# Block-sparse attention with a mixture-of-experts layer on 8 cores: a projection product less in each search round, value tiles moved into the first head's maxima

### What is the reference?

```python
def _mra2_full(Q, K, V):                      # 64 (batch, head) pairs, L = 2048, hd = 16, n = 64 blocks of 32
    Qh, Kh, Vh = (Qb.mean(2), Kb.mean(2), Vb.mean(2))
    low = jnp.einsum('bnd,bmd->bnm', Qh, Kh) * SCALE
    row_max = low.max(-1, keepdims=True)
    norm = low - row_max + band[None] * 5000.0
    top_vals, idx = jax.lax.top_k(norm.reshape(Bm, n * n), NUM_BLOCK)      # 256 block pairs of 4096
    hi_mask = (norm >= top_vals[:, -1][:, None, None])
    hi = jnp.einsum('bnqd,bnkd->bnqk', Qs, Ks) * SCALE                     # only the chosen block pairs
    attn = jnp.exp(hi - max_vals[bidx, qblk][..., None])
    ...                                                                    # plus the low-resolution term of the others
Q, K, V = heads(X @ Wq.T + bq), heads(X @ Wk.T + bk), heads(X @ Wv.T + bv)
x = _layernorm(x + attention(x))
x = _layernorm(x + ffn(x))                    # 15 routed experts and a shared one with a causal convolution
```

### What was edited?

Search rounds keep one projection product as filler in rounds 0 to 13 (14 products; two more run ahead of the search), and units are brought out of PSUM in rounds 1, 2, 3, 4, 6, 8, 10, 12 and 14. The 16 value tiles are no longer computed there but in `attend`, one pair of tiles at steps 4, 8, ..., 32, each tile with a third product of one row that adds the bias; ScalarE's copies of them go along, and GpSimd's additions of the bias are gone. Sums of signs and their matrix are in half precision. Behind the search, ScalarE counts and marks what lies above the threshold, and the three vector steps on totals become one. The exclusive-or of the keys runs on 16-bit halves.

```diff
@@ -175,8 +173,11 @@
         UNITS = [("k", cc, oh) for cc in range(KCH) for oh in range(HALVES)] + \
                 [("q", cc, oh) for cc in range(QCH) for oh in range(HALVES)]
         NU = len(UNITS)
-        EARLY, AFTER_MEANS, BEFORE_SEARCH = 6, 8, 8
-        FIRST_UNIT = BEFORE_SEARCH // HALVES - 1
+        EARLY, AFTER_MEANS, BEFORE_SEARCH = 6, 8, 10
+        FIRST_UNIT = 3
+        HALO_AFTER = 6
+        UNIT_AT = {1: 3, 2: 4, 3: 5, 4: 6, 6: 7, 8: 8, 10: 9, 12: 10, 14: 11}
+        PRODUCTS = NU * HALVES - BEFORE_SEARCH
         TIES = ROUNDS * DIGITS
         ENOUGH = PAIRS - 0.5
         LOW_UNIT = 2.0 ** -KEY_HALF
...
@@ -195,7 +196,7 @@
                     sp.dma_start(xt[:, KCH - 1, a], t["xt"][KCH - 1][:, a]).then_inc(xt_in[KCH - 1 + a], 16)
                 sp.dma_start(search[:], t["search"]).then_inc(search_in, 16)
                 sp.dma_start(wv[:], t["wv"]).then_inc(wv_in, 16)
-                sp.dma_start(bv_all[:], t["bv"].to_broadcast([P, D])).then_inc(wv_in, 16)
+                sp.dma_start(bv_row[:], t["bv"]).then_inc(wv_in, 16)
                 for k in range(QCH):
                     sp.dma_start(xq[:, k], t["xq"][k]).then_inc(xq_in[k], 16)
 
...
@@ -258,28 +261,15 @@
                     x = full_k[:, oh, cc * CHUNK:(cc + 1) * CHUNK] if which == "k" else full_q[:, n % 2]
                     pool.wait_ge(x_ready, n + 1)
                     nc.gpsimd.tensor_tensor(parts[:, n % 4, 1], x, parts[:, n % 4, 0], ALU.subtract).then_inc(split, 1)
-
-                pool.wait_ge(vlow_copied, 1)
-                pool.wait_ge(bias_scaled, 1)
-                for i in range(2):
-                    half = slice(i * NBLK, (i + 1) * NBLK)
-                    values = v[half, :, KT + i, 0:HD]
-                    nc.gpsimd.tensor_tensor(values, values, bv_block[half].rearrange("p (h d) -> p h d", h=HEADS),
-                                            ALU.add).then_inc(v_biased, 1)
-                    pool.wait_ge(v_biased, i + 1)
+                    if n == HALO_AFTER:
+
+                        pool.wait_ge(halo_copied, 1)
+                        for a in range(HALVES):
+                            nc.gpsimd.tensor_tensor(
+                                halo_bd[:, a], small[:, C_HEAD + a * HEADS:C_HEAD + (a + 1) * HEADS].unsqueeze(1).to_broadcast([P, HALO, HEADS]),
+                                halo_q[:, a].unsqueeze(2).to_broadcast([P, HALO, HEADS]), ALU.mult).then_inc(halo_bd_ready, 1)
 
                 pool.wait_ge(split, NU)
-                pool.wait_ge(halo_copied, 1)
-                for oh in range(HALVES):
-                    nc.gpsimd.tensor_tensor(
-                        halo_bd[:, oh], small[:, C_HEAD + oh * HEADS:C_HEAD + (oh + 1) * HEADS].unsqueeze(1).to_broadcast([P, HALO, HEADS]),
-                        halo_q[:, oh].unsqueeze(2).to_broadcast([P, HALO, HEADS]), ALU.mult).then_inc(halo_bd_ready, 1)
-
-                for j in range(KT):
-                    pool.wait_ge(v_packed, j // 2 + 1)
-                    values = v[:, :, j, 0:HD]
-                    nc.gpsimd.tensor_tensor(values, values, bv_all[:].rearrange("p (h d) -> p h d", h=HEADS), ALU.add).then_inc(v_biased, 1)
-                pool.wait_ge(v_biased, 2 + KT)
                 pool.wait_ge(halo_bd_ready, HALVES)
 
             @block.scalar
...
@@ -346,18 +336,13 @@
                                                     bias=bias_s[:, 0, oh:oh + 1], scale=SCALE * Q_UNIT)
                     last.then_inc(halo_copied, 1)
 
-                def pack(j):
-
-                    act.wait_ge(v_ready, j + 1)
-                    nc.scalar.activation(v[:, :, 2 * j:2 * j + 2, 0:HD].rearrange("p h j d -> p j h d"),
-                                         ps_v[:, j % 2].rearrange("p (j h d) -> p j h d", j=2, h=HEADS), ACT.Copy).then_inc(v_packed, 1)
-
                 def signs_of(r):
 
                     act.wait_ge(limits_ready, r + 1)
                     x = key_high if r < ROUNDS // 2 else norm[:]
-                    nc.scalar.activation(signed[:], x, ACT.Sign, bias=limits[:, DIGITS - 1:DIGITS], scale=-1.0,
-                                         accum_out=signs[:, 0:1]).then_inc(signs_counted, 1)
+                    with nc.allow_low_precision(reason="sums of signs are whole numbers of at most 512"):
+                        nc.scalar.activation(signed[:], x, ACT.Sign, bias=limits[:, DIGITS - 1:DIGITS], scale=-1.0 if r < ROUNDS else 1.0,
+                                             accum_out=signs[:, 0:1]).then_inc(signs_counted, 1)
 
                 for n in range(FIRST_UNIT):
                     unit(n)
...
@@ -369,25 +354,22 @@
                     signs_of(r)
                     if r == 0:
                         nc.scalar.activation(work[:], key_low, ACT.Copy, scale=LOW_UNIT)
+                        nc.scalar.activation(ge[:], key_high, ACT.Copy)
+                    if r in UNIT_AT:
+                        unit(UNIT_AT[r])
+                    if r == 4:
+                        halo()
+                    if r == 5:
                         block_values()
                         own_maxima()
-                    elif r < NU - FIRST_UNIT:
-                        unit(FIRST_UNIT + r - 1)
-                    elif r == NU - FIRST_UNIT:
-                        halo()
-                        unit(NU - 1)
-                        act.wait_ge(wv_in, 16 * 2)
-                        nc.scalar.activation(bv_block[:], bv_all[:], ACT.Copy, scale=float(BLK)).then_inc(bias_scaled, 1)
-                    else:
-                        pack(r - (NU - FIRST_UNIT) - 1)
-                for j in range(ROUNDS - (NU - FIRST_UNIT) - 1, KT // 2):
-                    pack(j)
+                signs_of(ROUNDS)
+                act.wait_ge(signs_counted, ROUNDS + 1)
+                nc.scalar.activation(ge[:], signed[:], ACT.Relu).then_inc(above_ready, 1)
                 act.wait_ge(scores_ready, 1)
                 nc.scalar.activation(hs[:], ps_qk[:, 0], ACT.Copy, scale=1.0 / SCORE_UNIT).then_inc(scores_copied, 1)
                 act.wait_ge(expanded, 1)
                 load_masks(act, qa, em, 0, 0, range(KCH // 2, KCH), mask_at[0])
                 act.wait_ge(scores_copied, 1)
-                act.wait_ge(v_packed, KT // 2)
 
             @block.vector
             def _(dve):
...
@@ -441,10 +423,11 @@
                 flips = tie_rank[:].bitcast(I32)
                 step(nc.vector.tensor_scalar(flips, key, 31, 1, ALU.arith_shift_right, ALU.logical_shift_right))
                 dve.wait_ge(adders_ready, 1)
-                step(nc.vector.tensor_tensor(key, key, flips, ALU.bitwise_xor))
+                key16, flips16 = norm[:].bitcast(I16), tie_rank[:].bitcast(I16)
+                step(nc.vector.tensor_tensor(key16, key16, flips16, ALU.bitwise_xor))
                 dve.sem_inc(limits_ready, 1)
 
-                totals = ps_m[:, 1, 0:TIES + 3]
+                totals = ps_m[:, 1, 0:TIES + 1]
                 for r in range(ROUNDS):
                     x = key_high if r < ROUNDS // 2 else norm[:]
                     unit = 4.0 ** (ROUNDS // 2 - 1 - r % (ROUNDS // 2)) * (1.0 if r < ROUNDS // 2 else LOW_UNIT)
...
@@ -460,22 +443,22 @@
                     elif r < ROUNDS - 1:
                         step(nc.vector.tensor_scalar(H, C, limits[:, 0:1], -0.5, ALU.add, ALU.add))
                         dve.wait_ge(signs_counted, 2)
-                        step(nc.vector.scalar_tensor_tensor(norm[:], key_high, H, work[:], ALU.subtract, ALU.add))
+                        step(nc.vector.scalar_tensor_tensor(norm[:], ge[:], H, work[:], ALU.subtract, ALU.add))
                         nc.vector.tensor_copy(limits[:], first_low[:]).then_inc(limits_ready, 1)
                         dve.wait_ge(limits_ready, r + 2)
 
 
                 step(nc.vector.tensor_scalar(TH, C, LOW_UNIT, limits[:, 0:1], ALU.mult, ALU.add))
-                step(nc.vector.tensor_scalar(V, TH, -LOW_UNIT / 2, None, ALU.add))
-                nc.vector.tensor_scalar(ge[:], norm[:], V, 0.0, ALU.is_ge, ALU.add, accum_out=NGE)
+                nc.vector.tensor_scalar(V, TH, -LOW_UNIT / 2, None, ALU.add)
+                nc.vector.tensor_scalar(limits[:, DIGITS - 1:DIGITS], TH, -1.0, LOW_UNIT, ALU.mult, ALU.add).then_inc(limits_ready, 1)
+                dve.wait_ge(limits_ready, ROUNDS + 1)
                 nc.vector.tensor_scalar(work[:], norm[:], V, 0.0, ALU.is_equal, ALU.add, accum_out=NEQ).then_inc(counted, 1)
                 dve.wait_ge(counted, ROUNDS + 1)
                 step(nc.vector.tensor_tensor_scan(tie_rank[:], work[:], work[:], 0.0, ALU.add, ALU.max))
                 dve.wait_ge(totalled, ROUNDS + 1)
-                step(nc.vector.tensor_scalar(NEED, totals[:, TIES:TIES + 1], -1.0, float(PAIRS), ALU.mult, ALU.add))
-                step(nc.vector.tensor_tensor(NEED, NEED, totals[:, TIES + 1:TIES + 2], ALU.add))
-                step(nc.vector.tensor_tensor(NEED, NEED, totals[:, TIES + 2:TIES + 3], ALU.subtract))
```

(122 more changed lines are left out.)

11 lines of the change are left out of this document (6 added, 5 removed).

### Where does the old version spend its time?

The page is one execution under the profiler, slowest core; times in us unless marked ns, Lnnn a source line. Parts: engine busy times, 40 slices in busy tenths (PEclk is TensorE's granted clock), DMA queues, the critical chain, the costliest instruction groups (busy, mean ns, idle before and its releaser), DMA issues. The chain is left out here.

```text
span 598.0 us, 12320 instructions; the slowest of 8 cores (584.9 to 598.0 us)
## 1 busy us (share of the span) xinstructions
PE 558.1 (93%) x4626; PEld 231.1 (39%) x4626; DVE 479.1 (80%) x804; ACT 392.5 (66%) x773; POOL 217.3 (36%) x288
## 2 busy tenths in 40 slices
PE   4799968899999999999999999999969899999994
PEld 1556841122323232323232323233325566566562
DVE  2656789989999999999999999995245976886565
ACT  1556320179999999999998999999774265252232
POOL 9225441201532554245424542454400333222330
PEclk9868795579999999999999999999998999999998
DMA  7422931035568555855586558652110000001001
GB/s 222 134 72 95 136 66 33 8 59 80 94 99 128 79 98 98 128 86 97 102 135 85 103 104 135 88 89 51 37 27 23 0 1 2 0 1 37 2 0 36
DMA packets 35314, 42.89 MB, mean 72 GB/s; under 512 B 8307, under 2 KB 25845, under 8 KB 35254
## 3 DMA queue, kind: packets, MB, share of 16 engines
q1 hardware_dynamic: 34614, 41.46, 37.9%
q10 hardware_dynamic: 640, 0.64, 0.4%
HBM read 33.02 MB, written 6.56 MB: 66 GB/s over the span
## 5 line engine op out<-in xcount | busy, mean ns | idle before, releaser
L981 DVE TENSOR_REDUCE mx<-s 128x1 f32<-128x1024 f32 x256 | 296.9, 1217 | 11.5 <-PE s L1116 9.9
L958 ACT ACTIVATE pt<-s 128x512 f32<-128x512 f32 x512 | 272.8, 600 | 28.7 <-PE s L1132 26.0
L1116 PE MATMUL s<-ka,qa 64*128 64x512 f16 x512 | 170.0, 408 | 5.8 <-DVE mx L981 2.9
L1156 PE MATMUL acc<-pt,v 128*32 128x256 f32 x2048 | 164.7, 394 | 0.9
L1132 PE MATMUL s<-qa,ka 64*128 64x512 f16 x512 | 161.4, 387 | 1.1 <-issue 0.7
L1156 PEld LDWEIGHTS acc<-pt,v 128*32 128x32 f32 x2048 | 40.9, 108 | 101.2 <-ACT pt L958 64.3
L1132 PEld LDWEIGHTS s<-qa,ka 64*128 64x128 f16 x512 | 35.3, 93 | 104.2 <-ACT pt L958 79.8
L1802 PE MATMUL gu<-x_hi,gu_w 128*128 128x512 f16 x232 | 73.6, 378 | 0.0
L1379 POOL TENSOR_TENSOR h_lo<-hh,h_hi 128x512 f16<-128x512 f32 x31 | 35.9, 1160 | 98.9 <-ACT h_hi L1431 98.9
L1470 ACT ACTIVATE sg<-gu 128x512 f32<-128x512 f32 x31 | 18.5, 596 | 72.6 <-PE gu L1802 68.7
L869 POOL TENSOR_TENSOR mb<-mfull,down 128x8 f16<-128x8 f32 x16 | 3.6, 223 | 159.7 <-DVE mfull L985 159.7
(11 more groups left out here) (284 smaller groups left out, 658.3 us busy)
## 6 DMA issues: line engine op xcount, KB each, us to landing
qa<-s_q SPq DMA_DIRECT2D x96, 128.0 KB, 4.4
ka<-s_k SPq DMA_DIRECT2D x96, 64.0 KB, 4.5
qa<-em SPq DMA_DIRECT2D x134, 16.0 KB, 1.8
s_k<-parts SPq DMA_DIRECT2D x8, 256.0 KB, 2.1
s_wide<-em SPq DMA_DIRECT2D x15, 128.0 KB, 5.1
qa<-s_wide SPq DMA_DIRECT2D x30, 64.0 KB, 4.3
gu_w<-in_gate SPq DMA_DIRECT2D x15, 128.0 KB, 4.2
gu_w<-in_up SPq DMA_DIRECT2D x15, 128.0 KB, 4.1
```

The costliest lines, as they stand in the source:

```text
L958: nc.scalar.activation(pt[:, tile % PTS], s2[:, entry % RINGS], ACT.Exp, scale=1.0 / SCORE_UNIT).then_inc(s2_free, 1)
L981: nc.vector.reduce_max(mx[:, h % TINY, tq, half:half + 1], s1[:, entry % 2].rearrange("p a k -> p (a k)"), AX_X).then_inc(s1_free, 1)
L1116: mm = nc.tensor.matmul(s1[:, entry % 2, w % 2], qa[0:ROWS, h % 2, kc, tq * P:(tq + 1) * P], ka[0:ROWS, h % 2, kc * CHUNK:(kc + 1) * CHUNK ...
L1156: last = nc.tensor.matmul(acc[i * VW:(i + 1) * VW, h % 2], v[:, h, k], probs, start=(k == 0), stop=(k == KT - 1))
```

### How long did it take before?

| what | value |
|---|---|
| time, median of 3 runs | 594.02 us (593.61 to 596.46) |
| the profiled execution's own time | 599.81 us |
| its span on the slowest core (core 6) | 598.0 us |
| busy in the span: TensorE, VectorE, ScalarE, GpSimd | 93%, 80%, 66%, 36% |
| granted TensorE clock, mean of core 6 | 0.934 |
| granted clock from 25.5 to 42.3 us, 42.3 to 52.9, 52.9 to 76.0 | 0.59, 1.00, 0.70 |
| granted clock from 76 to 87 us, 92 to 112, 112 to 135, 135 to 160 | 1.00, 0.50, 0.68, 1.00 |
| share of DMA time in use from 65 to 75 us | 1.04 to 1.07 |
| first maxima product of head 0 / first exponential's product | 90.25 us / 116.66 us |
| first operation of the first search round | 27.22 us |
| eight value records (one pair of tiles) at granted clock 1.00 | 1.97 us (76.35 us, L578) |

### Did it help?

The kernel now needs 8.2% more time.

The kernel went from 594.31 us (median of 4 runs) to 643.71 us: slower by 49.4 us, ratio 1.0823, 95% interval [1.0788, 1.0859]. One of the four runs took 682.35 us, with the cores of one die at a lower granted clock; the ratio and its interval leave it out. The profiled execution's slowest core had a span of 641.6 us at a mean granted TensorE clock of 0.890, against 598.0 us and 0.934 before.

What follows compares the result with a forecast made beforehand. TensorE was to become the bound in head 0's maxima, where the values are paid again. Terms: -4 (earlier maxima) + 19 (values) - 2 (fuller clock), given as about 12 us slower, 606 us; range 597 to 613.

Steps and rivals of the forecast that it cites:

- The step that failed: Value pairs in head 0's maxima: clock starts at half, rises after 10 to 14 us of dense work; 19 us more.
- nearly two stretches at half: Of eight stretches of maxima with a value pair, nearly two run at half clock: 10 + 9 = 19 us more.
- The size of four steps: Head 0's maxima with a value pair: TensorE bounds each of eight stretches, 3.85 us at full clock or 7.5 at half.
- the search: Search rounds fall from 3.3 to 2.2 to 2.5 us; with the masking behind it, minus 15 us at its end.
- what the search hands on: Last unit leaves in round 14, operand loads start near 68.5 us, maxima at 86 instead of 90.25 us: minus 4 us.
- The return at the exponentials: Where exponentials begin, a fuller clock may return 2 us.
- The sum: Whole kernel: -4 + 19 - 2, given as about 12 us slower, 606 us.

Runs made afterwards that it cites:

- the first two runs: Kernel after with the value tiles left out: 596.72 us; kernel after with the bias product over 128 rows instead of one: 609.45 us.

### Why was the prediction right on the direction and wrong on the size?

The forecast was 606 us and slower; the kernel took 643.7 us, 49.4 us more than before. Below, "the stretch" is the time from head 0's first maxima product to its first exponential's product, in which the eight pairs of value tiles now lie, and "four steps" are the steps from one pair to the next.

**The main cause.** The value tiles came into head 0's maxima with a bias product over one row behind each tile. Each change of row count there, between 64-row maxima, 128-row values and the one-row bias, leaves a weight load exposed: it begins only together with its own product, and not while the products before it run. TensorE's granted clock then stayed at 0.50 (1.2 GHz) for the whole stretch of 72.8 us, 63 us of it with records end to end, on all eight cores. With the bias product over 128 rows, the same number of products and columns, the clock rose 6 to 9 us after the stretch's beginning and the kernel took 609.5 us: 34.3 us less. With the bias over 64 rows, which leaves the loads exposed, it stayed at half (647.6 us); over 128 rows with 127 zero weights it rose (613.8 us); and with one wide one-row product for each pair, which leaves three changes of row count in four steps and not five, it rose as well (612.4 us), 8 to 10 us after the stretch's beginning on seven cores and 18 us on one. So exposed loads and not the count of working rows kept it down. Whether their number decides or the time lost at them stays open.

**The step that failed.** The forecast said that the clock, at half when the values begin, would rise after 10 to 14 us of dense work, as earlier in the trace, "so nearly two stretches at half" of the eight: 19 us were forecast for the values, 46.4 us came on every core, since all eight ran at half. In the kernel before, on the core that was read, the clock rose after 14 us in the search's value rounds (from 55 to 69 us), where products over 128 rows follow each other, and 10 us after the first exponential's product. In the value rounds the weight loads (timeline, start us, us) touch or overlap:

```profile
58.75 0.76 PEld L621 LDWEIGHTS ps_m<-signs,minus_half 128*128 128x128 f32 x2
59.39 0.55 PEld L622 LDWEIGHTS ps_m<-signs,minus_half 128*128 128x128 f32 x2
59.67 0.29 PEld L624 LDWEIGHTS ps_m<-cnt,adders 128*128 128x128 f16 x1
59.89 3.06 PEld L578 LDWEIGHTS ps_v<-wv,gu_w 128*128 128x128 f32 x8
```

The value stretch looked as dense by its busy share (63.15 of 63.15 us) and was not of that kind: each of its loads at a change of row count began 0.65 us or more after the end of the load before it, together with its own product. For products without exposed loads the forecast's rule held, even with room: with the bias over 128 rows the clock rose after 6 to 9 us and the stretch was 39 to 40.3 us, 13 to 14 us more than the 26.4 us before, where 19 us had been forecast.

**The size of four steps.** Forecast at 7.5 us at half clock and 3.85 us at full. Measured with one-row products: 8.12 us at half, 4.34 us at full (once dense products ahead of the stretch had brought the clock up); with 128 rows 3.75 us at full. The bias product was taken to cost what a value product of as many columns costs; the exposed loads were missing from the term, 0.6 us in every four steps at full clock.

**What was right: the search.** It was said that a round would fall to 2.2 to 2.5 us, bound by VectorE. It takes 2.2 to 2.3 us, all but two, and the search ends at 66.2 us and not 80.0 us on the core that was slowest before. But that core was not typical: over the cores the end moved from 73.2 to 64.6 us by the median, 8.6 us and not the 14 us forecast, as other cores had the full clock in more of the search (0.79 to 0.89 on four of them from 26 to 42 us, where the core that the forecast was read from had 0.57; from 53 to 76 us the seven others had 0.93 to 1.00 and that core 0.70).

**Right in its cause, wrong in its size and sign: what the search hands on.** It was said that most of the gain is lost because the last unit leaves PSUM in round 14, its store holds the operand loads back to about 68.5 us, the mask rows queue behind them, and the maxima start at 86 us and not 90.25 us: 4 us earlier. The cause was right: on the slowest core of the kernel after the operand loads begin at 68.0 us, and the mask, ready at 72.8 us, is issued on SyncE's queue at 81.9 us. But the 68.5 us came out by luck: from the start of the last unit's round to the loads the kernel before took 6.0 us (54.87 to 60.83 us) and not the 8 us put in, and round 14 began at 62.3 us and not at 60.5 us. The mask rows were put at 5 us from the end of the loads' issue; it took 8.5 us (80.49 to 88.96 us), as they wait in full DMA engines too: 4.2 to 5.6 us from issue to landing on the eight cores, 2.0 to 2.2 us before. And 90.25 us was the start on the slowest core alone. There the maxima now start at 88.8 us, 1.4 us earlier than before, but by the median of the cores at 87.6 us where they started at 83.4 us: 4.2 us later. With the value tiles left out altogether the kernel took 596.7 us, 1.0029 [0.9999, 1.0059] times the time before: the rest of the change is worth nothing that was measured.

**The return at the exponentials.** 2 us were forecast to come back from a fuller clock when the exponentials begin. The clock rose 7 to 10 us after the first exponential's product both before and after, so none of it came from there.

**The sum.** The terms, -4 + 19 - 2, add up to 13 us and 607 us, and not to the 12 and 606 given. Measured: +4.2 for the start, +46.4 for the stretch, by the medians of the cores, and 1.2 us less behind it, whose cause is open: 49.4 us.

**How the loss divides.** Rest of the change: 0.9 us (596.7 beside 595.8 us of the kernel before on the same chip), which is not clear of noise. Value tiles and bias beside the maxima without exposed loads: 609.45 - 596.72 = 12.7 us, since TensorE then needs 3.75 us for four steps in which VectorE needs 2.36 us, and begins at half clock. Exposed loads with the clock that they hold at half: 643.71 - 609.45 = 34.3 us; of these an estimated 4.7 us are the loads themselves at full clock (4.34 less 3.75 us, eight times), the rest is the clock. The three add up to 47.9 of 49.4 us; beside the first two runs the kernel before took 595.8 us, and 594.3 us beside the kernel after. With the clock brought to full ahead of the stretch, one-row products left it there for 34 us and the kernel took 617.0 us.

The Trainium skill's page "TensorE: Matmul & The Clock Gate", section "What's actually happening", says that the half rate is the default and that activity releases it. The runs agree that a full clock has to be earned, and show that end-to-end records are no proof of it: 63 us of them left it at 0.50. The same page, in its part on packing small products, section "The mechanism", names a background weight buffer as one way for a load to go ahead of running products, and then says that loads overlap them "only when row_grp differs". Here the measurement decides against the "only": a load over the same 128 rows began 0.43 us ahead of its product (92.60 and 93.03 us) while products over those rows ran, and the loads stand exposed, 0.65 us idle before them, where the row count changes from 128 to 64 or to one.

### What carries over to other kernels?

Before work is put under another engine's stage, ask what clock TensorE has there and whether the work is of a kind that lets it rise: a busy share of 100% does not say so; look whether the weight loads begin ahead of their products, while others run, or only together with them. A product over few rows among 128-row products was better padded to 128 rows with zero weights (613.8 us against 643.7 us here, with no other change; this rests on one kernel). A stage that ends earlier is worth nothing here until the transfers that the next one waits for also start earlier: look at what the last store now waits for, and on which queue the last loads stand. Neither an earlier last unit nor the mask rows on another queue was tried. And read a forecast from several cores: the slowest one had another clock in the search than the seven others.

### What did the runs show of the hardware that was not expected?

- The granted clock depended on exposed weight loads: it stayed at 0.50 through 63 us with five changes of row count in four steps and through 64 us with four, but was 1.00 after 8 to 18 us with three and after 6 to 9 us with the two at the maxima alone.
- The same instructions that never let the clock rise from half left it at full for 34 us once it was there.
- A 64-row and a one-row contraction between 128-row products cost the same: 1.15 us from the bias product's start to its successor at half clock with one row, 1.15 us with 64 rows, 0.85 us with 128.
- Small loads (16 KB) behind a queue's operand loads landed after 4.2 to 5.6 us and not 2.0 to 2.2 us, while the DMA engines were full: the delay was in the engines as well as in the queue.
- Whether the 64-row maxima products also hold the clock down by themselves was not tried; in the kernel before they ran at 0.50 for the 26.4 us of the stretch on every core, with VectorE as the bound and waits of 0.2 to 0.5 us between them on the slowest core.
